# A fused layer-norm, attention and expert kernel: one store per rotated tile, loads reordered in the routing stage, unread matmuls, last output in two halves

**Profile.** The page is one execution under the profiler, slowest core; times in us unless marked ns, Lnnn a source line. Parts: engine busy times, 40 slices in busy tenths (PEclk is TensorE's granted clock), DMA queues, the critical chain, the costliest instruction groups (busy, mean ns, idle before and its releaser), DMA issues.

```text
span 2873.0 us, 51332 instructions
## 1 busy us (share of the span) xinstructions
PE 2807.6 (98%) x17542; PEld 1577.9 (55%) x17542; DVE 2309.9 (80%) x2616; ACT 1467.3 (51%) x1844; POOL 2404.5 (84%) x1197
## 2 busy tenths in 40 slices
PE   6999999899999999999999999999999999999998
PEld 6445555455555555555555555555555555555554
DVE  7567887878888888888888888888888888888885
ACT  1577888564444444444444444444444444444443
POOL 2754444389999999999999999999999999999996
PEclk9999999899999999999999999999999999999999
DMA  9788777712111112121211121112111212121100
GB/s 366 280 286 272 249 253 250 240 40 48 36 46 38 47 38 50 35 48 37 50 36 48 37 50 36 47 37 50 36 48 37 50 36 48 37 50 35 49 12 25
DMA packets 132935, 252.22 MB, mean 88 GB/s; under 512 B 17178, under 2 KB 71322, under 8 KB 126755
## 3 DMA queue, kind: packets, MB, share of 16 engines
q1 hardware_dynamic: 123682, 218.67, 24.7%
q0 software_dynamic: 6144, 16.79, 1.9%
q10 hardware_dynamic: 2816, 13.11, 1.3%
HBM read 131.05 MB, written 117.44 MB: 86 GB/s over the span
## 4 chain that ended last, share of the span: by engine, by line
PE 92%; DVE 3%; ACT 2%; issue 2%; DMA 1%; POOL 0%; SPq 0%; ACTq 0%; DVEq 0%; POOLq 0%
PE s_bank L1059 30%; PE s_bank L1040 25%; PE a_bank L1024 8%; PE s_bank L1046 8%; PE s_bank L1097 4%; PE s_bank L716 4%; PE a_bank L701 3%; PE s_bank L546 2%; PE s_bank L1071 2%; PE s_bank L732 2%; PE s_bank L526 1%; DVE maxes L1163 1%; DMA y_rows<-work 1%; ACT probs L1135 1%; ACT acc L1141 1%
## 5 line engine op out<-in xcount | busy, mean ns | idle before, releaser
L1299 POOL TENSOR_TENSOR sums<-sums,probs 128x1024 f32<-128x1024 f32 x699 | 1773.6, 2537 | 67.4 <-POOL sums L1299 1.3
L1163 DVE TENSOR_REDUCE maxes<-a_bank 128x2 f32<-128x1024 f32 x1024 | 1203.2, 1226 | 131.0 <-PE a_bank L1024 130.8
L1135 ACT ACTIVATE probs<-s_bank 128x1024 f32<-128x1024 f32 x1024 | 1050.5, 1027 | 198.2 <-PE s_bank L1046 91.9
L1059 PE MATMUL s_bank<-probs,v_sb 128*64 128x512 f32 x4096 | 925.1, 594 | 0.2 <-ACT probs L1135 0.2
L1059 PEld LDWEIGHTS s_bank<-probs,v_sb 128*64 128x64 f32 x4096 | 286.3, 137 | 508.9 <-issue 478.4
L1145 ACT ACTIVATE o_raw<-s_bank 128x512 f32<-128x512 f32 x64 | 38.3, 599 | 1000.5 <-PE s_bank L1059 1000.5
L1046 PE MATMUL s_bank<-row_max,ones_row 64*128 64x512 f32 x2048 | 405.7, 390 | 0.0
L1040 PE MATMUL s_bank<-q_hl,k_first 64*128 64x512 f32 x2304 | 336.9, 396 | 1.5 <-ACT o_raw L1145 1.4
L1040 PE MATMUL s_bank<-q_hl,k_second 64*128 64x512 f32 x2304 | 336.0, 396 | 1.9 <-ACT probs L1135 1.8
L835 POOL TENSOR_TENSOR by_sin<-turned,sin_sb 128x512 f32<-128x512 f32 x124 | 158.2, 1276 | 210.3 <-ACT turned L767 201.0
L1040 PEld LDWEIGHTS s_bank<-q_hl,k_second 64*128 64x128 f32 x2304 | 192.6, 184 | 86.7 <-ACT probs L1135 64.1
(11 more groups left out here) (128 smaller groups left out, 2944.1 us busy)
## 6 DMA issues: line engine op xcount, KB each, us to landing
qk_scratch<-hi SPq DMA_DIRECT2D x128, 256.0 KB, 2.2
qk_scratch<-lo SPq DMA_DIRECT2D x128, 256.0 KB, 2.3
q_hl<-qk_scratch SPq DMA_DIRECT2D x192, 128.0 KB, 2.7
v_scratch<-v_half SPq DMA_DIRECT2D x16, 1024.0 KB, 4.8
v_sb<-v_scratch SPq DMA_DIRECT2D x64, 256.0 KB, 11.3
k_second<-qk_scratch SPq DMA_DIRECT2D x32, 512.0 KB, 8.9
k_first<-qk_scratch SPq DMA_DIRECT2D x28, 512.0 KB, 8.5
slot_rows<-zeros ACTq DMA_DIRECT2D x16, 640.0 KB, 11.5
```

The source lines that it names most:

```text
L1059: mm = nc.tensor.matmul(own(c, 0)[DH * u:DH * (u + 1), 0, :], v_sb[w][:, u, s, :], probs[:, 2 * s + u, :], start=(s == 0), stop=(s == KT - 1))
L1135: nc.scalar.activation(probs[:, 2 * s:2 * s + 2, :], own(c, s)[:, :, :], ACT.Exp, scale=SCALE).then_inc(exp_done, 1)
L1163: nc.vector.tensor_reduce(maxes[:, :, s // 4, s % 4:s % 4 + 1], a_bank[s % 2][:, :, :], AX.X, ALU.max).then_inc(max_done, 1)
L1299: nc.gpsimd.tensor_tensor(total[:, :, :], probs[:, 0:2, :] if n == 1 else total[:, :, :], term, ALU.add).then_inc(add_done, 1)
```

**Old kernel.**

| what | us |
| --- | --- |
| median of three runs (2875.03 to 2880.05) | 2875.47 |
| the profiled execution, its own time | 2874.82 |
| its span in the profile | 2873.0 |
| TensorE busy | 2807.6 (98%) |
| VectorE busy | 2309.9 (80%) |
| ScalarE busy | 1467.3 (51%) |
| GpSimd busy | 2404.5 (84%) |
| chain that ended last: share of TensorE | 92% |
| TensorE busy in the stretch 0 to 10, 10 to 20, 20 to 30, 30 to 40, 40 to 50 | 0.00, 4.10, 8.05, 8.03, 9.34 |
| VectorE busy in the same stretches | 1.95, 8.56, 7.65, 9.66, 9.66 |
| DMA in the stretches from 20 to 60 | 419 to 423 GB/s |
| ScalarE's table load ahead of attention's first exponential (from 559.38) | 1.28 |

**Reference program.**

```python
xn = layernorm(x)                                      # no scale, no shift
h = layernorm(xn) * ln_scale + ln_bias
c_q, c_kv = h @ w_down_q.T, h @ w_down_kv.T
q, k, v = heads(c_q @ w_up_q.T), heads(c_kv @ w_up_k.T), heads(c_kv @ w_up_v.T)
q, k = rope(q), rope(k)
attn = softmax(q @ k.T / 8) @ v
attention = merge(attn) @ w_out.T + xn
top_vals, top_idx = top_k(xn @ router_w, 2)            # routing of every token
weight = softmax(top_vals)
experts = sum over the 2 choices of weight * ((silu(xn @ gate[e]) * (xn @ up[e])) @ down[e])
out = x + attention + experts
```

**Patch.** Five things. (1) In the first stage the normalisation of a chunk moves from VectorE to ScalarE (one activation per tile, with a shift that VectorE makes ahead), and the clears of the slot rows are issued behind it; the loads on the SyncE queue come in another order, with waits of their own. (2) TensorE gets 13 matmuls of 512 columns there whose results nobody reads. (3) In the second stage the high and low part of a rotated tile lie in one SBUF tile and go out in one store of 512 KB, issued when the low part is done, where there were two of 256 KB. (4) ScalarE runs a one-column exponential ahead of attention's first. (5) At the end 22 unread matmuls run ahead of the last output matmuls, and the last sum and store are made in two halves of 256 rows each.

```diff
     PICKS = 6
+    BUSY = [1, 0, 4, 3, 2, 2, 1]
...
             load(0)
             sp.dma_start(ident[:, :], identity).then_inc(ident_in, 16)
-            sp.dma_start(scale_sb[:, :], ln_scale).then_inc(ident_in, 16)
-            sp.dma_start(bias_sb[:, :], ln_bias).then_inc(ident_in, 16)
             load(1)
-            sp.dma_start(router_sb[:, :, :], router.rearrange("(k p) e -> p k e", p=P)).then_inc(weights_in, 16)
-            sp.dma_start(iota_sb[:, :], iota).then_inc(weights_in, 16)
             load(2)
+            sp.dma_start(router_sb[:, :, :], router.rearrange("(k p) e -> p k e", p=P)).then_inc(router_in, 16)
+            sp.dma_start(iota_sb[:, :], iota).then_inc(router_in, 16)
+            load(3)
+            sp.dma_start(scale_sb[:, :], ln_scale).then_inc(scales_in, 16)
+            sp.dma_start(bias_sb[:, :], ln_bias).then_inc(scales_in, 16)
+            sp.dma_start(earlier_sb[:, :], earlier).then_inc(weights_in, 16)
+            load(4)
             sp.dma_start(wdq_sb[:, :, :], wdq.rearrange("(k p) c -> p k c", p=P)).then_inc(weights_in, 16)
             sp.dma_start(wdkv_sb[:, :, :], wdkv.rearrange("(k p) c -> p k c", p=P)).then_inc(weights_in, 16)
+            load(5)
             sp.dma_start(wuv_sb[:, :], wuv).then_inc(weights_in, 16)
-            sp.dma_start(earlier_sb[:, :], earlier).then_inc(weights_in, 16)
-            for n in range(3, CHUNKS):
+            for n in range(6, CHUNKS):
                 load(n)
...
-            def normalise1(n):
+            def shift(n):
 
                 dve.wait_ge(rstd1_set, n + 1)
-                for j in range(CT):
-                    t = CT * n + j
-                    nc.vector.tensor_scalar(xn_all[:, t, :], xn_all[:, t, :], moments1[:, t, 0:1], rstd1[:, t:t + 1],
-                                            ALU.subtract, ALU.mult).then_inc(norm1, 1)
+                nc.vector.scalar_tensor_tensor(shift1[:, tiles(n)], moments1[:, tiles(n), 0], -1.0, rstd1[:, tiles(n)], ALU.mult, ALU.mult
+                                               ).then_inc(shift1_set, 1)
...
             for n in range(CHUNKS):
                 if n + 1 < CHUNKS:
                     statistics1(n + 1)
-                if n == 0:
-                    dve.wait_ge(ident_in, 48)
-                normalise1(n)
+                shift(n)
                 if n == 1:
-                    dve.wait_ge(weights_in, 16 * 6)
+                    dve.wait_ge(router_in, 32)
                 if n > 1:
                     pick(n - 2)
                 if n == 2:
...
                 if n == 4:
                     statistics2(1)
                 if n == 5:
+                    dve.wait_ge(scales_in, 32)
...
+            def normalise1(n):
+
+                act.wait_ge(shift1_set, n + 1)
+                for t in range(CT * n, CT * (n + 1)):
+                    nc.scalar.activation(xn_all[:, t, :], xn_all[:, t, :], ACT.Identity, bias=shift1[:, t:t + 1], scale=rstd1[:, t:t + 1]
+                                         ).then_inc(norm1, 1)
...
             act.wait_ge(zeros_set, 1)
+            nc.scalar.activation(ratio[:, 0:1], zeros[:, 0:1], ACT.Identity)
             for n in range(CHUNKS):
+                normalise1(n)
+                if n > 0:
+                    turn_out(n - 1)
                 clear(2 * n)
                 clear(2 * n + 1)
-                turn_out(n)
+            turn_out(CHUNKS - 1)
...
+            def keep_busy(count):
+
+                for _ in range(count):
+                    nc.tensor.matmul(v_bank[0][:, :], ident[:, :], xn_all[:, 0:2, :].rearrange("p t d -> p (t d)"), start=True, stop=True)
...
-            pe.wait_ge(ident_in, 48)
+            pe.wait_ge(ident_in, 16)
             for n in range(CHUNKS):
                 turn1(n)
                 if n == 1:
-                    pe.wait_ge(weights_in, 16 * 6)
+                    pe.wait_ge(router_in, 32)
                 if n > 0:
                     router_logits(n - 1)
                 if n == 4:
                     turn2(0)
                 if n == 7:
                     turn2(1)
+                if n < len(BUSY):
+                    keep_busy(BUSY[n])
             router_logits(CHUNKS - 1)
+            pe.wait_ge(weights_in, 16 * 4)
...
-        hi = [m.sb(f"hi{u}", [P, CH], F32R) for u in range(DEEP)]
-        lo = [m.sb(f"lo{u}", [P, CH], F32R) for u in range(DEEP)]
+        hi_lo = [m.sb(f"hi_lo{u}", [P, 2, CH], F32R) for u in range(DEEP)]
+        hi, lo = [[hi_lo[u][:, part, :] for u in range(DEEP)] for part in range(2)]
...
-                    sp.wait_ge(hi_done, s)
-                    sp.dma_start(qk_scratch[pair][:, 2 * part, at], hi[(s - 1) % DEEP][:, :].bitcast(F32)).then_inc(stored[(s - 1) % DEEP], 16)
                     sp.wait_ge(lo_done, s)
-                    sp.dma_start(qk_scratch[pair][:, 2 * part + 1, at], lo[(s - 1) % DEEP][:, :].bitcast(F32)).then_inc(stored[(s - 1) % DEEP], 16)
+                    sp.dma_start(qk_scratch[pair][:, 2 * part:2 * part + 2, at], hi_lo[(s - 1) % DEEP][:, :, :].bitcast(F32)
+                                 ).then_inc(stored[(s - 1) % DEEP], 16)
...
-                    need(act, stored[v], 32 * ((s - 1) // DEEP))
+                    need(act, stored[v], 16 * ((s - 1) // DEEP))
...
-                    need(dve, stored[v], 32 * ((s - 1) // DEEP))
+                    need(dve, stored[v], 16 * ((s - 1) // DEEP))
...
+                if n == B * QC - 1:
+                    tiles = slice(CT * n + CT // 2, CT * (n + 1))
+                    sp.wait_ge(acc_half, 1)
+                    sp.dma_start(out_t[:, CT * n:CT * n + CT // 2, :], acc[:, CT * n:CT * n + CT // 2, :]).then_inc(out_done, 16)
...
+                ends = isinstance(g, int) and g == GROUPS
+                if ends:
+                    pe.wait_ge(max_done, KT * GROUPS)
+                    for u in range(22):
+                        head = slice(DH * (u % 2), DH * (u % 2 + 1))
+                        nc.tensor.matmul(a_bank[0][:, u % 2, :], q_hl[QC - 1][head, 0, 0:P], k_hl[1][head, 0, 0:CH], start=True, stop=True)
                 pe.wait_ge(norm_done, g)
                 for t in range(CT):
+                    if ends and t == CT // 2:
+                        mm.then_inc(op_half, 1)
...
                     experts_ended(act)
+                    nc.scalar.activation(o_raw[:, 0:1], rstd1[:, 0:1], ACT.Exp, scale=SCALE)
...
+                if isinstance(g, int) and g == GROUPS:
+                    need(dve, acc_done3, g - 1)
+                    dve.wait_ge(mixed, g)
+                    for half, ready, added in ((0, (op_half, 1), acc_half), (1, (op_done, g), acc_done3)):
+                        at = acc[:, tile + CT // 2 * half:tile + CT // 2 * (half + 1), :].rearrange("p t d -> p (t d)")
+                        dve.wait_ge(*ready)
+                        nc.vector.tensor_tensor(at, own(c, 1)[:, half, :], at, ALU.add).then_inc(added, 1)
+                    return
```

More of the change, by code:

```diff
@@ L126, in phase_norm @@
         minus_half = m.sb("minus_half", [P, TILES])
+        shift1 = m.sb("shift1", [P, TILES])
         logits = m.sb("logits", [P, CT, E])
@@ L149, in phase_norm @@
         ident_in = m.sem("ident_in")
+        scales_in = m.sem("scales_in")
+        router_in = m.sem("router_in")
         weights_in = m.sem("weights_in")
@@ L160, in phase_norm @@
         rstd1_set = m.sem("rstd1_set")
+        shift1_set = m.sem("shift1_set")
         rstd2_set = m.sem("rstd2_set")
@@ L678, in _ @@
             for u in range(DEEP):
-                sp.wait_ge(stored[u], 32 * (STEPS // DEEP))
+                sp.wait_ge(stored[u], 16 * (STEPS // DEEP))
             for u in range(2):
@@ L759, in step @@
                     for u in range(DEEP):
-                        act.wait_ge(stored[u], 32 * (8 // DEEP))
+                        act.wait_ge(stored[u], 16 * (8 // DEEP))
                     load_first(n)
@@ L895, in phase_attention @@
         l_done = m.sem("l_done")
+        op_half = m.sem("op_half")
+        acc_half = m.sem("acc_half")
         rsum_set = m.sem("rsum_set")
@@ L912, in experts_ended @@
             for stored in done.stored:
-                eng.wait_ge(stored, 32 * (PAIRS * 8 // len(done.stored)))
+                eng.wait_ge(stored, 16 * (PAIRS * 8 // len(done.stored)))
             for kept in done.y_kept:
@@ L1002, in _ @@
                 sp.dma_start(out_t[:, tiles, :], acc[:, tiles, :]).then_inc(out_done, 16)
-            sp.wait_ge(out_done, 16 * B * QC)
+            sp.wait_ge(out_done, 16 * (B * QC + 1))
         @block.tensor
```

**Predicted.** The prediction took TensorE to set the first stage's pace once the latents begin, and to bound the second stage. From 2875.5 us it subtracted 16 (latents), 1.3 (exponential) and 1 (end): 2857 us, range 2848 to 2868.

**After the run.** New time over old: 1.0157, so slower.

The changed kernel takes 2921.9 us (median of four runs, 2920.03 to 2923.74) where the kernel before takes 2876.2 (four runs); the ratio is 1.0157, with a 95% interval of 1.0139 to 1.0174. It is slower, by 45.7 us.

The account below looks back on a forecast made before the run.

Parts of the forecast that it names:

- One 512 KB store costs 0, give or take 3 us: Second stage, bound by TensorE: one store, four buffers deep, neither shortens nor lengthens it; 0, give or take 3 us.
- The latents begin near 50 us, and the kernel's end moves by as much, 16 us: First stage: latents start near 50 us instead of 66.47, TensorE setting the pace to the stage's end; 16 us gained.
- the feared case of a low clock throughout: First stage: clock stays low, unread products cost 21 us, latents begin some 14 us later; about 2887 us; slower given 0.05.
- The end and the early exponential: Early exponential takes a 1.28 us table load off the path; at the end, split sum and smaller last store gain about 1 us.

**Why the prediction was wrong.**

**The main cause was not in the sum at all: where ScalarE's loop lies in the instruction stream.** The forecast was 2857 us, a gain of 18; the measured time is 2921.9, a loss of 45.7. The change puts 34 instructions more on ScalarE ahead of attention's rolled loop (32 of them the normalising activations, the others two one-column activations). Nothing inside the loop changed, but its head now stands two instructions ahead of a boundary at which code is fetched. At each of the five branches back ScalarE first waits about 3 us for its loop head, as before, then runs two instructions and waits 5 to 8 us more for the next piece; TensorE, which needs the exponentials, goes idle, and its clock falls to 1.2 GHz for 7 to 10 us. The five groups concerned take 233.3 us instead of 187.9, which is 45.4 us, and all other differences of the two kernels cancel. The second stops alone add up to 35.6 us; the rest fits the low clock behind them, at which six score matmuls took 1.28 us instead of 0.69. The kernel before with 34 empty instructions on ScalarE took 2922.5 us; with 18 it took 2895.3, and the second stop came 18 instructions behind the head instead of 2; the changed kernel with 8 empty instructions more, which carry the head past the boundary, took 2884.6. Each of the fifteen second stops in the traces with 2 or 18 instructions left ended 1.42 to 1.44 us after an 8 KB packet of an instruction queue had landed, so they were waits for code. The step that failed: the prediction argued from the lines that the diff touches and took attention's groups as they were, a difference of nothing without a reason, where 45.4 us lay.

The Trainium skill (Runtime: NRT & Kernel Launch, section Instruction fetch mechanics) says that "a taken branch whose target isn't in the current 2-page window forces a DMA fetch of the target page before execution can continue". The trace agrees, with 2.4 to 3.5 us at every branch back of ScalarE in all these runs (the loop's five turns). The same section has code refilled in pieces of 16 KiB; here one instruction queue moved 16 KB a packet (2.54 MB in 155 before the change) and the other 8 KB (1.12 MB in 138), and it is with the 8 KB packets that ScalarE's stops end, so the measurement decides for this kernel.

Why ScalarE has the second piece only 8.0 to 11.3 us after the branch, where the first needs about 3, stays open: its packet moves for 0.6 us and begins 6.0 to 9.2 us after the branch, and what holds it up is only argued. At that time SyncE issues the loads of the next keys and values (from 1138.38 to 1143.65 us at the changed kernel's first turn; the DMA engines' busy share was 0.97 from 1139.5 to 1147.2), and the fetch may stand behind them. A kernel with those loads put elsewhere was not tried.

**"One 512 KB store costs 0, give or take 3 us": wrong by its size.** It cost 14.5 us: the changed kernel with the 8 empty instructions took 2884.6 us, and 2870.0 with two stores as well, the high part's as soon as it is made. The prediction looked at the four buffers of the rotated tiles, which ScalarE indeed never waited for between 200 and 520 us, and not at what follows on the same queue: the store of the experts' rows has two buffers, landed 3.1 us after its issue instead of 2.4, and ScalarE's waits for it were 49.6 us between 200 and 520 us with one store and 22.4 with two. The stage's chain, on TensorE before, then ran through those stores, and where they came late the steps stretched.

**"The latents begin near 50 us, and the kernel's end moves by as much, 16 us": the first half nearly right, the second wrong.** With the unread matmuls turning a chunk and its router products fell from 1.97 and 3.23 us to 0.87 and 1.71, with a granted clock of 2.4 GHz from 32.8 to 53.3 us, and the feared case of a low clock throughout did not come; no kernel without them was tried. The latents began at 54.7 instead of 66.5 us, 11.8 us earlier. The unread matmuls were not all in idle time: 6.8 us of them (1.71, 4.12 and 0.95) stand in the chain ahead of the latents. And what follows was no longer bound by TensorE alone: the next latents had to wait for slots, for four scatters on GpSimd, for the reciprocal deviations queued behind them and for VectorE, until 84.6 us. The stage's last values came 7.5 us earlier (154.9 against 162.4), and after the last store of values, 6.8 us instead of 5.6, the second stage began 6.2 us earlier. The prediction moved a whole chain by the gain of its first link without asking which other chain is the next longest.

**The end and the early exponential: right in size, or nearly.** From the last copy to the end it took 8.7 us instead of 10.0, 1.2 us less (about 1 was said), and the stretch from attention's first maxima to its first copy became 1.3 us shorter (1.28 was said). Alone in the kernel before, the exponential shortened that stretch by 0.8 us. As a gain by itself it cannot be told from nothing: it gave a ratio of 0.9994 (0.9985 to 1.0002).

**Left open.** With the 8 empty instructions on ScalarE the changed kernel is still 0.24% slower than the one before (0.15 to 0.34%); with two stores as well it is 0.2% faster (0.08 to 0.31%). In the profiled executions of both, GpSimd lost its small lead in attention and its last sums came late, which lengthened the end to 16.1 and 18.2 us; these two executions took 2890.6 and 2874.0 us, above their medians of 2884.6 and 2870.0, so that the usual end may be shorter. Without the early exponential the end is 8.7 us again, but as much is lost at the start of attention. That the length of the first group hangs on which of VectorE and GpSimd begins first there fits all eight traces (35.7 to 35.8 us against 39.2 to 39.4), but was not tried by itself.

**What to carry to other kernels.**

In a kernel with a rolled loop, instructions added anywhere ahead of the loop move its head; after such a change, look at the groups in which the loop branches back, and at "issue" time on the engine that feeds the others there, before anything else is blamed. If the head lies just ahead of a boundary at which code is fetched, a few empty instructions on that engine win the time back (37 us here for 8). Merging two stores can delay what shares their queue (3.1 us to landing instead of 2.4 here), so ask which buffer is freed by the next store on it; and when the first link of a chain gets faster, name the chain that is then the longest.

**What the runs showed of the hardware that was not expected.**

- A branch back cost ScalarE 2.4 to 3.5 us of code fetch even at the best place, and where the piece of code behind it was waited for, it was there only 8.0 to 11.3 us after the branch: with 36 instructions between head and boundary nothing was lost by it, with 18 it cost 3.4 to 4.2 us a turn, with 2 it cost 5.2 to 7.9 us.
- The same sum on VectorE took 2.48 us when a sum on GpSimd had begun 0.18 us ahead of it and 0.49 us when it began first, by 0.08 us. The Trainium skill (GPSIMD Engine Reference, section Specifications) says that GpSimd's access to SBUF is shared with VectorE, with contention for VectorE instructions that have two inputs in SBUF; the two durations agree with that.
- GpSimd's branch back took 2.5 to 3.1 us where it came ahead of the copy of the group's values on ScalarE or with it, and 4.5 to 9.9 us where it came 0.5 us or more behind that copy (at every turn of the two kernels with 8 empty instructions and the early exponential, and 6.9 us at the first turn of the changed kernel). In the two kernels the lag grew to about 15 us over the loop; in the changed kernel it was gone after ScalarE's second stop at that turn.
